# GpSimd's elementwise products of a state-space scan and of a windowed filter, each issued as four smaller instructions

## The chip, the cores and the metric

One Trainium2 chip, all 8 cores. Each core runs the same program on two of the batch's 16 images and writes its own part of the output; the cores exchange nothing. The metric is the device time of the slowest core in microseconds (us), the median of the runs of a kernel.

## What is computed

Input x is (16, 96, 32, 32) in float32. Four blocks follow one another, each on a group-normalised x and each added to x:

```
x = x + L0(gn(x))   # per-channel likelihood: small nets of 1-3-3-3-1 units, tanh, sigmoid
x = x + L1(gn(x))   # long convolution with a 55x55 implicit kernel, by Fourier transforms
x = x + L2(gn(x))   # selective state-space layer on the 1024 pixels as a sequence
x = x + L3(gn(x))   # 5x5 involution: filters computed per pixel, 8 heads
```

The last two are what the change touches. L2 has 192 inner channels with 16 states each; for time step t

```
dA = exp(d_t[..., None] * A)
h = dA * h + (d_t * u_t)[..., None] * B_t[:, None, :]
y_t = einsum('bdn,bn->bd', h, C_t)
```

L3 multiplies, for each of the 25 taps of a 5x5 window, the shifted pixels by that tap's filter (one value per pixel and head, 12 channels share it) and adds the 25 products.

## The kernel before, in words

**The scan.** (Channel, state) rows are laid out 128 at a time: 8 channels by 16 states, 1024 time steps along the row. An image has 24 such tiles (NSCAN), so a core has 48, and tile q of an image passes through these steps, each on an engine of its own:

1. SyncE loads `du` (d times u, from DRAM, each channel's row copied to its 16 states) into one of RING = 9 buffers `hs`, up to four steps ahead of tile q's turn (L1425). A buffer comes free when a group of three tiles has been summed on TensorE.
2. GpSimd multiplies it in place by B (`inflow`, L1342): 128x1024, both operands in SBUF. This is the inflow product.
3. TensorE spreads d over the states (L1685), ScalarE takes the exponential in PSUM (L1829).
4. VectorE runs the recurrence (`scan_tile`, L2013). One of its operands is in PSUM.
5. The states are multiplied by C (`times_c`, L1358): by VectorE, with the states in PSUM, or for tiles 4, 13, 19 of the first image and 4, 9, 19 of the second (POOL_HC) by GpSimd, with the states in SBUF.
6. TensorE sums over the states, three tiles at a time (`ysum`, L1570), after a lag of four steps (YLAG).

**Around it.** The program of every engine is written out as `turn(b, ...)` with a loop over steps q = 0 to 23, so the order of work is fixed by hand: at each step q there is a tile of image b and, beside it, some of the next image's preparation (`front`) or of the image before's L3 (`tail`). Turn 0 scans image 0, turn 1 scans image 1 and does image 0's taps, turn 2 does image 1's taps without a scan. On VectorE the preparation holds a chain of products on 96x1024 tiles in SBUF (L2038, L2044, L2050, L2055, L2060) and, once, the addition of L1's output to image 1 (L2143).

**The taps.** `tap_product` (L1302) is 128 pixels by 8 rows of 96 channels (128x768), both operands in SBUF. For image 0, ten even-numbered taps (0 to 18) go to VectorE and fifteen (POOL_TAPS: odd ones up to 19, and 20 to 24) to GpSimd. TensorE adds each product into PSUM by a multiplication with the identity (L1666), in the order of the taps and in its own program's order:

```
TAPS_AT = [[13 + n * 11 // 20 for n in range(20)] + [NSCAN + q for q in (0, 3, 3, 5, 7)], [10] * 8 + [11] * 17]
...
for n in taps_of(b - 2, NSCAN + q - 1) if b >= 2 else []:
    add_tap(b - 2, n)
...
if tail and q == (3 * (ROUNDS - 1) + YLAG) % NSCAN:
    ysum(b - 1, ROUNDS - 1)
```

So in turn 2 TensorE adds tap 19 at step 0, tap 20 at step 1, and behind tap 20, in the same step, comes the last `ysum` of image 1, from which everything that is left of image 1 follows. The products rotate through NP = 7 buffers `tapped`. Image 1's taps are all VectorE's.

GpSimd's own order within a step is: inflow of tile q, then the product with C of tile q - 2 if it is GpSimd's, then its taps of that step. Each of these counts on a semaphore that other engines wait for.

Of the kernel before, what the change touches and what calls it, by code (L numbers as in the profile page):

```python
# [26 lines left out]
ALU = mybir.AluOpType  # L27
# [3 lines left out]
BATCH, C, H, W = 16, 96, 32, 32  # L31
B = BATCH // CORES
L = H * W
# [42 lines left out]
HEADS = 8  # L76
TAPS = K5 * K5
# [3 lines left out]
SB = H // RB  # L81
# [987 lines left out]
NP = 7  # L1069
# [60 lines left out]
def stage_c(nc, env, I, D, out):  # L1130

    with ExitStack() as ctx:
        early, late = Arena(env["early"]), Arena(env["late"])

        def sem(name):
            return ctx.enter_context(nc.semaphore(name))
# [18 lines left out]
        u, gate1, bst, cst = [], [], [], []  # L1155
# [13 lines left out]
        xs = late.take([128, K5, SH, C])  # L1169
        fs = late.take([128, SB, TAPS * HEADS])  # L1170
        tapped = [late.take([128, SB * C]) for i in range(NP)]
# [37 lines left out]
        s_dbu = Signal(sem("dbu_done"), NSCAN)  # L1209
        s_h = Signal(sem("scan_done"), NSCAN)  # L1210
        s_hc = [Signal(sem("hc_done_dve")), Signal(sem("hc_done_pool"))]
# [6 lines left out]
        s_mul = [Signal(sem("tap_product_dve")), Signal(sem("tap_product_pool"))]  # L1218
# [17 lines left out]
        def wait(eng, signal, turn, n):  # L1236

            value = signal.at(turn, n)
            if value > 0:
                eng.wait_ge(signal.sem, value)  # L1240
# [28 lines left out]
        def on_pool(d, n):  # L1269

            return n in POOL_TAPS[d]
# [23 lines left out]
                e, m = divmod(m, TAPS)  # L1295
                eng.wait_ge(s_add.sem, tap_count(e, m if summed(e, m) else m + 1, summed))

        def tap_product(engine, d, n):

            di, dj = TAP_ORDER[n]  # L1300
            k = di * K5 + dj
            return engine.tensor_tensor(  # L1302
                tapped[(d * TAPS + n) % NP][:].rearrange("p (s h g) -> p s h g", s=SB, h=HEADS),
                xs[:, dj, di:di + SB, :].rearrange("p s (h g) -> p s h g", h=HEADS),
                fs[:, :, k * HEADS:(k + 1) * HEADS].unsqueeze(3).broadcast_to([128, SB, HEADS, C // HEADS]), ALU.mult)

        def steps_at(steps, q):

# [2 lines left out]
        def taps_of(d, on):  # L1311

            return [n for n in range(TAPS) if TAPS_AT[d][n] == on]
# [9 lines left out]
        def wait_operands(eng, d, n):  # L1323

            wait(eng, s_fs, d, 4)
            dj = TAP_ORDER[n][1]
            if dj == HALO:
                wait(eng, s_xs, d, 3)
            else:
                wait(eng, s_shift[dj], d, s_shift[dj].per)  # L1330
            wait_tap_free(eng, d, n)

        def tile(img, q):

            return hs[(img * NSCAN + q) % RING]

        def inflow(eng, engine, b, par, q):

            turn, slot = divmod(b * NSCAN + q, RING)
            wait(eng, s_bc, b, s_bc.per)  # L1340
            eng.wait_ge(s_du[slot], 16 * (turn + 1))
            engine.tensor_tensor(tile(b, q)[:], tile(b, q)[:], bst[par][:], ALU.mult).then_inc(s_dbu.sem, 1)  # L1342

        def state(img, q):

            return tile(img, q) if q in POOL_HC[img] else pd[q % 2]
# [8 lines left out]
        def times_c(eng, engine, img, par, q, k):  # L1355

            wait(eng, s_h, img, q + 1)
            engine.tensor_tensor(tile(img, q)[:], state(img, q)[:], cst[par][:], ALU.mult).then_inc(s_hc[k].sem, 1)  # L1358

        def sums_out(eng, copy, d, k):  # L1360

# [5 lines left out]
        def turns(eng, turn):  # L1367

            use = BankUse(True, True, False, [0] * SPARE, spare, join=True)
            turn(0, use, front=True, scan=True)  # L1370
            for b in range(1, B):
                use = BankUse(b < B - 1, True, True, use.after(), spare)
                turn(b, use, front=b < B - 1, scan=True, tail=True)

            use = BankUse(False, False, True, use.after(), [pd[0][:, 0:HALF], pd[0][:, HALF:L]])
            turn(B, use, tail=True)
# [512 lines left out]
        @block.gpsimd  # L1889
        def _(p):  # L1890
            nc.gpsimd.memset(eps[:], EPS).then_inc(ready, 1)
            nc.gpsimd.memset(seq_dt[:, 0:KCONV - 1], 0.0).then_inc(ready, 1)
            nc.gpsimd.memset(ones[:], 1.0).then_inc(ready, 1)
            for w in range(2):

                nc.gpsimd.memset(env["prod"][1][w][:, :, :, NF:FPAD], 0.0).then_inc(s_pad, 1)
            p.wait_ge(ready, 3)

            def turn(b, use, front=False, scan=False, tail=False):
                par = b % 2  # L1900
                for q in range(NSCAN):
                    if scan:
                        inflow(p, nc.gpsimd, b, par, q)
                        if q - 2 in POOL_HC[b]:
                            times_c(p, nc.gpsimd, b, par, q - 2, 1)
                    for d, step in ((b - 2, NSCAN + q), (b - 1, q)):
                        for n in taps_of(d, step) if tail and d >= 0 else []:
                            if on_pool(d, n):
                                wait_operands(p, d, n)
                                tap_product(nc.gpsimd, d, n).then_inc(s_mul[1].sem, 1)  # L1910


            turns(p, turn)

        @block.vector
        def _(v):
# [86 lines left out]
            def turn(b, use, front=False, scan=False, tail=False):  # L2003
# [69 lines left out]
                for q in range(NSCAN):  # L2073
# [12 lines left out]
                    if q < HLAG and tail:  # L2086
                        times_c(v, nc.vector, d, 1 - par, NSCAN + q - HLAG, 0)
# [263 lines left out]
```

## Time and profile before

| | us |
|---|---|
| median of 3 runs | 501.27 |
| the runs | 501.77, 501.27, 498.68 |
| the profiled execution | 502.18 |
| its span on the slowest core, core 1 | 500.4 |
| spans of all eight cores | 491.5 to 500.4 |
| core 1: VectorE busy | 391.7 |
| core 1: GpSimd busy | 161.9 |

The profiled execution took 1.8 us more than its slowest core's span from first to last instruction. Times in the rows below are microseconds from the start of core 1's span. The engines are called PE (TensorE), PEld (its weight loads), DVE (VectorE), ACT (ScalarE), POOL (GpSimd) and SP (SyncE, which issues the DMAs). On core 1 the scans run from 217.7 to 442.0 us.

### The profile page before, as it was taken

What the parts mean: (1) busy time and instruction counts of PE and PEld (TensorE: products, weight loads), DVE (VectorE), ACT (ScalarE), POOL (GpSimd) and SP (SyncE); (2) the same over time, 40 slices, a digit from 0 to 9 for tenths busy, and PEclk for the clock granted to TensorE, in tenths of its full rate; (3) what the DMA queues carried; (4) which work ended last, traced back from release to release, by engine and by line L of the source; (5) the groups of instructions that cost most, each with busy time, mean ns of one, the idle gap of its engine ahead of it and who ended that gap; (6) DMA issues with size and microseconds to landing.
All of it is one profiled execution on the core that took longest, in us unless ns stands there. A gap on an engine that the chain in (4) does not pass through costs nothing.

```text
span 500.4 us, 4212 instructions; the slowest of 8 cores (491.5 to 500.4 us)
## 1 busy us (share of the span) xinstructions
PE 369.6 (74%) x1354; PEld 160.3 (32%) x1354; DVE 391.7 (78%) x464; ACT 214.7 (43%) x281; POOL 161.9 (32%) x97
## 2 busy tenths in 40 slices
PE   1418999878795986676498862769557979868976
PEld 1107533223232421222133211213135435325543
DVE  3766676869876405779998999779999999954994
ACT  3253688956311426155825882265842122301000
POOL 0460000000100000073656656083845893940000
PEclk9855899979977597686879976658757898989999
DMA  4770050400000003693278581592576960000700
GB/s 83 160 164 3 0 137 22 114 2 0 0 0 3 1 0 83 158 233 94 65 191 224 138 195 46 116 255 72 155 190 160 244 159 3 1 0 8 207 5 31
DMA packets 17342, 46.52 MB, mean 93 GB/s; under 512 B 5115, under 2 KB 6841, under 8 KB 17197
## 3 DMA queue, kind: packets, MB, share of 16 engines
q1 hardware_dynamic: 17321, 46.26, 38.3%
q8 instruction: 11, 0.18, 0.2%
q14 instruction: 10, 0.08, 0.1%
HBM read 30.45 MB, written 2.62 MB: 66 GB/s over the span
## 4 chain that ended last, share of the span: by engine, by line
DVE 31%; PE 21%; issue 8%; ACT 4%; DMA 3%; SPq 1%; POOL 0%; DVEq 0%; ACTq 0%; POOLq 0%
DVE delta_rows L2013 12%; DVE late L1302 6%; PE spare L1520 3%; PE ysum L1570 3%; PE spare L1581 3%; DVE late L1358 3%; PE ysum L1666 2%; DMA late<-du_scratch 2%; PE delta_rows L1685 2%; DVE late L2013 2%; ACT delta_rows L1829 1%; PE delta_rows L153 1%; DMA late<-late 1%; PE spare L1666 1%; PE delta_rows L1529 1%
## 5 line engine op out<-in xcount | busy, mean ns | idle before, releaser
L1342 POOL TENSOR_TENSOR late<-late,early 128x1024 f32<-128x1024 f32 x48 | 101.9, 2135 | 85.7 <-DMA late<-du_scratch 84.8
L2013 DVE TENSOR_TENSOR_SCAN delta_rows<-delta_rows,late 128x1024 f32<-128x1024 f32 x42 | 96.1, 2287 | 8.2 <-POOL late L1342 5.1
L1829 ACT ACTIVATE delta_rows<-delta_rows,w_nega 128x1024 f32<-128x1024 f32 x48 | 52.1, 1086 | 112.4 <-PE delta_rows L1685 112.3
L1685 PE MATMUL delta_rows<-dstk,w_sel 96*128 96x512 f32 x96 | 45.7, 562 | 45.7 <-DVE late L1358 40.0
L1358 DVE TENSOR_TENSOR late<-delta_rows,early 128x1024 f32<-128x1024 f32 x42 | 51.4, 1223 | 1.3
L1570 PE MATMUL ysum<-late,w_ysel 128*32 128x512 f32 x192 | 43.6, 817 | 2.9 <-DVE late L1358 2.9
L1685 PEld LDWEIGHTS delta_rows<-dstk,w_sel 96*128 96x128 f32 x96 | 18.6, 226 | 79.0 <-DVE late L1358 49.3
L1302 DVE TENSOR_TENSOR late<-late 128x768 f32<-128x768 f32 x35 | 40.0, 1183 | 0.0
L1666 PE MATMUL spare<-late,w_eye 128*128 128x384 f32 x100 | 36.7, 509 | 3.5 <-DVE late L1302 3.4
L1358 POOL TENSOR_TENSOR late<-late,early 128x1024 f32<-128x1024 f32 x6 | 15.3, 2551 | 50.1 <-DVE late L2013 50.1
L589 DVE SCALAR_TENSOR_TENSOR early<-early,late,h 96x512 f32<-96x512 f32 x24 | 17.7, 737 | 16.1 <-ACT early L816 15.9
L902 PE MATMUL h<-early,late 128*96 128x512 f32 x48 | 28.8, 685 | 0.6 <-DVE late L578 0.6
L1666 PE MATMUL ysum<-late,w_eye 128*128 128x384 f32 x76 | 26.0, 493 | 4.0 <-DVE late L2071 4.0
L909 PE MATMUL h<-early,late 96*96 96x512 f32 x48 | 26.2, 628 | 2.6 <-DVE early L589 2.6
L1302 POOL TENSOR_TENSOR late<-late 128x768 f32<-128x768 f32 x15 | 25.1, 1687 | 5.2 <-DVE late L2118 5.2
L769 POOL TENSOR_TENSOR late<-late 96x1 f32<-96x1 f32 x4 | 2.2, 554 | 74.1 <-DVE late L641 74.1
L1666 PEld LDWEIGHTS spare<-late,w_eye 128*128 128x128 f32 x100 | 19.3, 198 | 17.5 <-DVE late L1302 6.0
L816 ACT ACTIVATE early<-h,late 96x512 f32<-96x512 f32 x24 | 16.3, 680 | 15.5 <-PE h L902 15.3
L597 DVE SCALAR_TENSOR_TENSOR late<-t,late,h 96x512 f32<-96x512 f32 x24 | 17.7, 739 | 2.4 <-ACT t L823 2.3
L823 ACT ACTIVATE t<-h,late 96x512 f32<-96x512 f32 x24 | 16.3, 680 | 6.5 <-PE h L909 6.1
L1666 PEld LDWEIGHTS ysum<-late,w_eye 128*128 128x128 f32 x76 | 14.0, 190 | 15.6 <-DVE late L2071 7.1
L1520 PE MATMUL spare<-early,w_wconv 96*96 96x512 f32 x32 | 17.4, 707 | 0.0
(266 smaller groups left out, 623.2 us busy)
## 6 DMA issues: line engine op xcount, KB each, us to landing
late<-du_scratch SPq DMA_DIRECT2D x48, 512.0 KB, 8.6
dstk<-early SPq DMA_DIRECT2D x16, 192.0 KB, 3.8
early<-late SPq DMA_DIRECT2D x21, 128.0 KB, 2.4
late<-late SPq DMA_DIRECT2D x4, 567.0 KB
early<-bc_scratch SPq DMA_DIRECT2D x4, 512.0 KB, 6.9
late<-late SPq DMA_DIRECT2D x4, 504.0 KB, 5.2
du_scratch<-early SPq DMA_DIRECT2D x4, 384.0 KB, 3.0
late<-late SPq DMA_DIRECT2D x2, 697.5 KB, 7.0
```

Source lines behind the costliest of these rows:

```text
L589: nc.vector.scalar_tensor_tensor(out=u2[k % 2][:], in0=t2[k % 2][:], scalar=env["tanh_f"][:, 3 + s:4 + s], in1=h2[k % 2][0:C], op0=ALU.mul ...
L902: nc.tensor.matmul(h2[k % 2][0:C], env["w2"][:, s, :], tin[par][side][:, s, half(h)], start=True, stop=True).then_inc(s_h2.sem, 1)
L909: nc.tensor.matmul(h3[k % 2][:], env["w3"][:, s, :], u2[k % 2][:], start=True, stop=True).then_inc(s_h3.sem, 1)
L1302: return engine.tensor_tensor(tapped[(d * TAPS + n) % NP][:].rearrange("p (s h g) -> p s h g", s=SB, h=HEADS), xs[:, dj, di:di + SB, :].re ...
L1342: engine.tensor_tensor(tile(b, q)[:], tile(b, q)[:], bst[par][:], ALU.mult).then_inc(s_dbu.sem, 1)
L1358: engine.tensor_tensor(tile(img, q)[:], state(img, q)[:], cst[par][:], ALU.mult).then_inc(s_hc[k].sem, 1)
L1520: mm = nc.tensor.matmul(spare[c][0:DC, :], env["wconv"][:, k, c * DC:c * DC + DC], seq[:, h * HALF + k:h * HALF + k + HALF], start=(k == 0 ...
L1570: mm = nc.tensor.matmul(py[p, half(h)], env["ysel"][:, g % 4, :], tile(b, 3 * r + i)[:, half(h)], start=False, stop=(g % 4 == 3))
L1666: mm = nc.tensor.matmul(inv_sum(d, k), env["eye128"][:], tapped[(d * TAPS + n) % NP][:, k * SB * C // 2:(k + 1) * SB * C // 2], start=Fals ...
L1685: mm = nc.tensor.matmul(pd[q % 2][:, half(h)], sel, dstk[j][:, half(h)], start=True, stop=True)
L1829: nc.scalar.activation(pd[q % 2][:], pd[q % 2][:], ACT.Exp, scale=env["nega"][:, c * NG + g:c * NG + g + 1]).then_inc(s_da.sem, 1)
L2013: nc.vector.tensor_tensor_scan(state(img, q)[:], pd[q % 2][:], tile(img, q)[:], 0.0, ALU.mult, ALU.add).then_inc(s_h.sem, 1)
```

## The change

GpSimd's inflow products and its products with C are issued as four instructions of 256 columns each, and its tap products as four of two rows of 96 channels (192 columns). Only the last of the four counts on the semaphore, and all waits stand ahead of the first. VectorE's products with C (k = 0) and VectorE's taps (parts = 1) stay whole. GpSimd's 69 instructions of this kind in the scan become 276; no other engine's program changes.

```diff
-        def tap_product(engine, d, n):
+        def tap_product(engine, d, n, parts=1):
 
             di, dj = TAP_ORDER[n]
             k = di * K5 + dj
-            return engine.tensor_tensor(
-                tapped[(d * TAPS + n) % NP][:].rearrange("p (s h g) -> p s h g", s=SB, h=HEADS),
-                xs[:, dj, di:di + SB, :].rearrange("p s (h g) -> p s h g", h=HEADS),
-                fs[:, :, k * HEADS:(k + 1) * HEADS].unsqueeze(3).broadcast_to([128, SB, HEADS, C // HEADS]), ALU.mult)
+            rows = SB // parts
+            for s in range(0, SB, rows):
+                last = engine.tensor_tensor(
+                    tapped[(d * TAPS + n) % NP][:].rearrange("p (s h g) -> p s h g", s=SB, h=HEADS)[:, s:s + rows],
+                    xs[:, dj, di + s:di + s + rows, :].rearrange("p s (h g) -> p s h g", h=HEADS),
+                    fs[:, s:s + rows, k * HEADS:(k + 1) * HEADS].unsqueeze(3).broadcast_to([128, rows, HEADS, C // HEADS]), ALU.mult)
+            return last
...
-            engine.tensor_tensor(tile(b, q)[:], tile(b, q)[:], bst[par][:], ALU.mult).then_inc(s_dbu.sem, 1)
+            for part in quarters():
+                last = engine.tensor_tensor(tile(b, q)[:, part], tile(b, q)[:, part], bst[par][:, part], ALU.mult)
+            last.then_inc(s_dbu.sem, 1)
+
+        def quarters():
+
+            return [slice(i * L // 4, (i + 1) * L // 4) for i in range(4)]
...
-            engine.tensor_tensor(tile(img, q)[:], state(img, q)[:], cst[par][:], ALU.mult).then_inc(s_hc[k].sem, 1)
+            for part in quarters() if k else (slice(0, L),):
+                last = engine.tensor_tensor(tile(img, q)[:, part], state(img, q)[:, part], cst[par][:, part], ALU.mult)
+            last.then_inc(s_hc[k].sem, 1)
...
-                                tap_product(nc.gpsimd, d, n).then_inc(s_mul[1].sem, 1)
+                                tap_product(nc.gpsimd, d, n, 4).then_inc(s_mul[1].sem, 1)
```

GpSimd's row of instructions where image 0's first taps lie between the inflow products of image 1's tiles 14 to 17 (L1302 is a tap, L1342 an inflow product; the waits in brackets are those that stand ahead of a row):

```order
L1302 TENSOR_TENSOR late<-late 128x768 [waits pixels_done,filters_done]
L1342 TENSOR_TENSOR late<-late,early 128x1024 [waits du3_loaded,bc_spread]
L1302 TENSOR_TENSOR late<-late 128x768 [waits shifted1,filters_done]
L1342 TENSOR_TENSOR late<-late,early 128x1024 [waits du4_loaded,bc_spread]
L1302 TENSOR_TENSOR late<-late 128x768 [waits tap_added,shifted1,filters_done]
```

The same place in the changed kernel, where the lines are L1304 and L1346:

```order
L1304 TENSOR_TENSOR late<-late 128x192 [waits pixels_done,filters_done]
L1304 TENSOR_TENSOR late<-late 128x192 x3
L1346 TENSOR_TENSOR late<-late,early 128x256 [waits du3_loaded,bc_spread]
L1346 TENSOR_TENSOR late<-late,early 128x256 x3
L1304 TENSOR_TENSOR late<-late 128x192 [waits shifted1,filters_done]
L1304 TENSOR_TENSOR late<-late 128x192 x3
L1346 TENSOR_TENSOR late<-late,early 128x256 [waits du4_loaded,bc_spread]
L1346 TENSOR_TENSOR late<-late,early 128x256 x3
```

The order of the products is the same; each is now one quarter with the waits and three behind it that wait for nothing.

## Rows read from the trace of the kernel before

**Rows 1.** Stretch 385 to 443.4: length; busy PE, PEld, DVE, ACT, POOL; clock, DMA.

```profile
385.00:443.40 58.40, 50.44 (x177) 25.37 (x176) 57.85 (x34) 13.25 (x12) 48.38 (x26) 0.91 0.40 98
```

**Rows 2.** VectorE's groups of 212 to 443.4: busy, mean ns, idle before.

```profile
L1302 DVE TENSOR_TENSOR late<-late 128x768 f32<-128x768 f32 x10 | 17.6, 1763 | 0.0
L2055 DVE TENSOR_TENSOR early<-early 96x1024 f32<-96x1024 f32 x3 | 8.7, 2903 | 0.1
```

**Rows 3.** GpSimd's largest group of 212 to 443.4.

```profile
L1342 POOL TENSOR_TENSOR late<-late,early 128x1024 f32<-128x1024 f32 x48 | 101.9, 2135 | 85.7 <-DMA late<-du_scratch 84.8 <-issue 0.4
```

**Rows 4.** Timeline, two places of the scan: start, duration, instruction.

```profile
225.89 3.06 DVE L2143 TENSOR_TENSOR x<-x,early 96x1024 f32<-96x1024 f32 x1
...
303.65 1.20 DVE L2050 TENSOR_TENSOR early<-early 96x1024 f32<-96x1024 f32 x1
303.81 2.90 POOL L1358 TENSOR_TENSOR late<-late,early 128x1024 f32<-128x1024 f32 x1 [8.20 <-DVE late L2013]
304.88 2.90 DVE L2055 TENSOR_TENSOR early<-early 96x1024 f32<-96x1024 f32 x1
```

**Rows 5.** Timeline of VectorE's and GpSimd's products, 402 to 415.

```profile
402.54 1.50 POOL L1302 TENSOR_TENSOR late<-late 128x768 f32<-128x768 f32 x1
404.00 2.00 POOL L1342 TENSOR_TENSOR late<-late,early 128x1024 f32<-128x1024 f32 x1
404.10 2.71 DVE L1302 TENSOR_TENSOR late<-late 128x768 f32<-128x768 f32 x1
405.95 2.71 POOL L1342 TENSOR_TENSOR late<-late,early 128x1024 f32<-128x1024 f32 x1
...
410.19 2.71 DVE L1302 TENSOR_TENSOR late<-late 128x768 f32<-128x768 f32 x1
...
412.05 2.21 POOL L1302 TENSOR_TENSOR late<-late 128x768 f32<-128x768 f32 x1
```

**Rows 6.** Timeline of VectorE, 392 to 435: four more of its taps.

```profile
392.71 2.21 DVE L1302 TENSOR_TENSOR late<-late 128x768 f32<-128x768 f32 x1
...
399.43 1.28 DVE L1302 TENSOR_TENSOR late<-late 128x768 f32<-128x768 f32 x1
...
416.28 0.95 DVE L1302 TENSOR_TENSOR late<-late 128x768 f32<-128x768 f32 x1
...
434.09 2.22 DVE L1302 TENSOR_TENSOR late<-late 128x768 f32<-128x768 f32 x1
```

**Rows 7.** The chain that ended last, one of its VectorE taps.

```profile
428.00 2.70 DVE late L1302
```

**Rows 8.** Timeline of the weights' preparation, 34 to 40.

```profile
34.20 0.64 DVE L562 TENSOR_SCALAR early<-early 128x400 f32<-128x400 f32 x1
34.57 0.71 POOL L784 TENSOR_TENSOR w_wconv<-early 96x192 f32<-96x192 f32 x1
34.87 0.84 DVE L567 SCALAR_TENSOR_TENSOR early<-early 128x400 f32<-128x400 f32 x1
35.24 0.91 POOL L784 TENSOR_TENSOR w_wconv<-early 96x192 f32<-96x192 f32 x1
...
36.62 0.84 DVE L567 SCALAR_TENSOR_TENSOR early<-early 128x400 f32<-128x400 f32 x1
37.00 0.52 POOL L785 TENSOR_TENSOR w_bdt<-w_perd 96x2 f32<-96x2 f32 x1
...
39.33 0.56 DVE L567 SCALAR_TENSOR_TENSOR early<-early 128x384 f32<-128x384 f32 x1
```

**Rows 9.** Timeline of GpSimd at 87: a subtraction that ran by itself.

```profile
86.94 1.27 POOL L514 TENSOR_TENSOR late<-late 96x512 f32<-96x512 f32 x1 [25.31 <-ACT late L837]
```

**Rows 10.** Timeline: scan of tile 25, GpSimd's tap 20, the last ysum.

```profile
331.46 2.30 DVE L2013 TENSOR_TENSOR_SCAN delta_rows<-delta_rows,late 128x1024 f32<-128x1024 f32 x1 [0.61 <-POOL late L1342]
...
435.45 2.21 POOL L1302 TENSOR_TENSOR late<-late 128x768 f32<-128x768 f32 x1
...
443.38 3.60 PE L1570 MATMUL ysum<-late,w_ysel 128*32 128x512 f32 x12 [2.88 <-DVE late L1358]
```

## The prediction, made before the changed kernel ran

> **What bounds the kernel now.** I read the busy shares first, then the table of stretches, the chain that ended last, and last the timeline, instruction by instruction, where VectorE and GpSimd both work. In the last stretch of the scan, 385 to 443.4, VectorE is busy 57.85 of 58.4 us and GpSimd 48.38 [rows 1]: VectorE sets the pace there, and GpSimd has 10 us to spare. The groups say that VectorE loses part of that time inside its own instructions: its taps average 1.76 us and L2055 2.90 us [rows 2], though the same tap also runs in 0.95 us, at 416.28 [rows 6] and L2050, of the same shape as L2055, in 1.20 [rows 4].
>
> The timeline says why. VectorE's tap at 404.10 starts 0.10 after a GpSimd product that ends at 406.00, and itself ends at 406.81, 0.81 behind it. The next GpSimd product starts at 405.95 and takes 2.71 in place of 2.00: it now waits for VectorE [rows 5]. In these rows, two instructions that each read two tensors in SBUF exclude one another for the whole of an instruction. L2055 behind L2050 is the same case: GpSimd's product with C got in between the two and held L2055 up by 2.90 - 1.20 = 1.70 [rows 4]. The scan and VectorE's products with C read one operand from PSUM and keep their times.
>
> What VectorE lost so on core 1: L2143 3.06 - 1.20 = 1.86 [rows 4]; L2055 3 x 1.70 = 5.1 [rows 2]; its taps 17.6 - 10 x 0.94 = 8.2 [rows 2] (six of the ten waited: 1.77 at 404, 410 and 428, 1.28 at 393 and 434, 0.34 at 399 [rows 5 to 7]). Together 15.2. The tap at 428.00 lies on the chain with all of its 2.70 [rows 7]; the others, L2143 and L2055 lie on it too, but for one tap's part, so nearly all of this is on the path. That is the most that shorter GpSimd instructions could give back, if they cost GpSimd nothing.
>
> **What a quarter costs GpSimd.** No row shows a 256-column product or a 192-column tap. Back to back, whole products start 1.95 apart (404.00 to 405.95), whole taps 1.46 (402.54 to 404.00) [rows 5]. From the end of the VectorE instruction that it waited for, GpSimd needs 406.81 to 408.66 = 1.85 for 1024 columns, and 412.90 to 414.26 = 1.36 for 768 [rows 5]; so 0.10 of the spacing lies before the exclusive part. L784, 192 columns, issued four times in a row without waits in between, needs 34.84 to 35.28 = 0.44, so about 0.54 alone. L785, 2 columns, needs 37.46 to 37.52 = 0.06, so about 0.16 alone [rows 8].
>
> With 0.16 fixed, a tap quarter costs (1.46 + 3 x 0.16) / 4 = 0.48 and a product quarter (1.95 + 0.48) / 4 = 0.61. With the 192-column row, a tap quarter costs 0.54 and a product quarter, on the line between 192 and 1024 columns, 0.65. The other ends: nothing fixed gives 0.365 and 0.49; and L514, 512 columns in 1.27 [rows 9], against 1024 in 2.00 gives 0.5 fixed and (1.46 + 1.5) / 4 = 0.74 and 0.86. I take 0.53 and 0.63, between the two rows of [rows 8] and nearer the one of the same size: each product grows from 1.95 to 2.52, each tap from 1.46 to 2.12.
>
> One rule of the Trainium skill speaks against the change: its page GPSIMD Engine Reference, section 7 (Performance pitfalls for Q7 kernels), counts about 102 cycles for each small read command, not overlapped with the one before. An estimate from that page, at two commands an instruction and 1.2 GHz, is 0.17 us for each extra instruction, and the sum below would then end about 6 us under the time before. The 2-column row agrees with it (0.16), the 192-column row asks for a little more.
>
> **What it gives VectorE.** A VectorE instruction that meets a running product waits for a quarter. Behind L2050, L2055 waits for the quarter's exclusive part, 0.63 - 0.10 = 0.53 in place of 1.85: 1.32 less, three times, 4.0. L2143, which came at the start of a product, saves about 1.4. Before the last stretch this is 5.4. Against it stands one place where the scan waits for the inflow product itself, tile 25 at 331.46 [rows 10]: 0.57 more. Elsewhere in the first 385 us inflow products are ready several us before their scan and wait for their loads (84.8 us of idle [rows 3]), so their growth of 0.57 is hidden there. **Net before 385: 4.8 gained.**
>
> In the last stretch the six waits of 8.2 in total shrink to about 0.45 each behind a product and 0.35 behind a tap, 2.3 in all, and the other four taps meet a GpSimd that is now hardly ever idle, 0.3 each: 8.2 - 2.3 - 1.2 = 4.7. If VectorE still set the pace, the stretch from GpSimd's first tap (385.06) to the last ysum (443.38 [rows 10]) would fall from 58.3 to 53.6.
>
> **What is late next: GpSimd.** The last ysum stands in TensorE's program behind the addition of tap 20, which is GpSimd's. Until the end of that tap (435.45 + 2.21 = 437.66 [rows 10]) GpSimd does 11 taps, 10 inflow products and 1 product with C. Before: 11 x 1.46 + 11 x 1.95 = 37.5, waits for VectorE 5, idle 10. After: 11 x 2.12 + 11 x 2.52 = 51.0. All ten VectorE taps now meet it, at 0.71 each (2.71 - 2.00 [rows 5]): 7.1. Tap 20's addition with what lies around it: 1.5. Sum 59.6, with no idle time left. That is above VectorE's 53.6 and above the 58.3 of before: **the stretch gets 1.3 longer**, and the last ysum waits for GpSimd, not for VectorE's last product with C. After the ysum no wait between the two engines is left: taps 21 to 24 of GpSimd end 8 us later, VectorE's next taps and TensorE's additions of 21 to 24 come behind 451.
>
> **Sum.** -4.8 + 1.3 = -3.5: the profiled 502.2 becomes 498.7. The median stood 0.9 under the profiled execution, so I predict **497.7** against 501.27. The waits of the other cores are the same instructions, so I let core 1 stand for all.
>
> **The rivals.**
>
> *Cheap quarters.* At 0.16 fixed the last stretch is 11 x 1.94 + 11 x 2.43 + 8.6 = 56.7, a gain of 1.6; with less, VectorE sets 53.6, and the whole gain is 4.7 + 4.8 to 5.4 = 10. Time 491 to 495. For it: the 2-column row, and that taps of 768 columns and products of 1024 lie on a line through nearly zero. Against it: the 192-column row. Chance 0.28.
>
> *GpSimd becomes the bound by more.* This is the one that ends slower. It costs 66 extra instructions in the last stretch, each at the fixed cost h, so the stretch is 46.1 + 66 h. It eats all of the gain of 4.8 from h = 0.26 on, and makes the kernel 1% slower from 0.33 on. At L514's 0.5 the stretch is 79 and the time 517; at 0.35 it is 69 and the time 507. Against it: 192 columns in 0.44 from the lock's release leave no room for 0.5. For it: L514, and that taps read an operand repeated over 12 channels, which no small instruction of the trace does. Chance 0.14.
>
> *The lock is not handed over between quarters that wait for nothing.* VectorE would then wait for four quarters, 2.5 in place of 2.0, and lose about 0.5 at each of 12 meetings: with the GpSimd stretch about 508. Against it: L567 at 34.87 ran between two L784 that have no wait between them, and took 0.84 in place of 0.56 [rows 8]. Chance 0.04.
>
> *Nothing to see.* The DMA of image 1's first loads or the granted clock takes back what the first 385 us give. Time 500 to 503. Chance 0.10.
>
> **How the numbers follow.** The forecast, fixed costs of 0.17 to 0.25 and 495 to 501, has 0.44. A measurement of this kernel can tell about 1%, 5 us, from no change: 496.3 is the border, which lies inside the forecast. Faster by over 1%: 0.28 and a third of the forecast, 0.42. Slower by over 1%: most of the two slower rivals, 0.15. Within 1%: 0.43. The range leaves out the dear end of GpSimd's bound and the lock that is kept, and a little of the cheap end: 490.5 to 506.
>
> **What the changed profile would show.** VectorE's taps in the last stretch near 1.3 us on average and L2055 near 1.6. The quarters back to back 0.63 apart for 256 columns and 0.53 for 192. GpSimd busy nearly all of the last stretch, with TensorE waiting for its taps 15, 17, 19 or 20, and the last ysum released by tap 20. I am wrong if quarters start under 0.58 or over 0.70 apart, if GpSimd still has idle time there, or if VectorE's waits do not shrink at all.

## The result, and the profile after

| | before | changed |
|---|---|---|
| median of the runs beside one another | 501.70 (6 runs) | 495.56 (6 runs) |
| ratio, 95% interval | | 0.989 (0.986 to 0.992) |
| profiled execution | 502.18 | 496.34 |
| span of the slowest core | 500.4 (core 1) | 494.5 (core 4) |

The kernel is 1.1% faster, and 495.56 lies 2.1 under the forecast of 497.7, inside the range. Measured again as `changed_again`, it gave 0.988 (0.983 to 0.992). Medians here are of the executions that were not slowed by a lower granted clock on some cores. The parts do not agree with the forecast as well as the sum. The next table holds the span of each kernel's profile cut at the same events, as the mean of the eight cores.

| stage | before | changed | difference |
|---|---|---|---|
| start to scan of tile 0 | 215.96 | 215.62 | -0.3 |
| scan of tile 0 to 24 | 107.19 | 105.47 | -1.7 |
| scan of tile 24 to GpSimd's first tap | 57.42 | 58.29 | +0.9 |
| last stretch: first tap to last ysum | 58.07 | 55.90 | -2.2 |
| last ysum to the end | 57.03 | 55.33 | -1.7 |

I had written -4.8 for the second and third rows together, +1.3 for the last stretch and nothing for the tail. They measured -0.8, -2.2 and -1.7 in this pair of profiles.

The last stretch in the table of stretches (core 4; length; busy PE, PEld, DVE, ACT, POOL; clock, DMA) answers to [rows 1]:

```profile
383.40:439.20 55.80, 50.21 (x174) 25.68 (x173) 51.29 (x34) 13.25 (x12) 55.74 (x92) 0.91 0.44 105
```

GpSimd is now busy all of it (55.74 of 55.80, 48.38 before) and VectorE has 4.5 us to spare. The groups of 212 to 439.2 answer to [rows 2] and [rows 3]:

```profile
L1304 DVE TENSOR_TENSOR late<-late 128x768 f32<-128x768 f32 x10 | 10.9, 1086 | 0.0
L2049 DVE SCALAR_TENSOR_TENSOR early<-early 96x1024 f32<-96x1024 f32 x3 | 5.1, 1710 | 0.0
L2066 DVE TENSOR_TENSOR early<-early 96x1024 f32<-96x1024 f32 x3 | 4.6, 1544 | 0.1
...
L1346 POOL TENSOR_TENSOR late<-late,early 128x256 f32<-128x256 f32 x192 | 124.1, 681 | 68.5 <-DMA late<-du_scratch 68.5
```

VectorE's taps fell from 1763 ns to 1086, near their 0.94 alone, and L2066 (the old L2055) from 2903 to 1544. L2049, the old L2038, takes 1710 in the mean though 1.20 is its time alone: this is new. The timeline shows an orderly meeting first, then two others (core 4, rows between left out):

```profile
395.32 3.14 POOL L1346 TENSOR_TENSOR late<-late,early 128x256 f32<-128x256 f32 x4
...
396.89 1.07 DVE L1304 TENSOR_TENSOR late<-late 128x768 f32<-128x768 f32 x1
...
398.42 1.93 POOL L1304 TENSOR_TENSOR late<-late 128x192 f32<-128x192 f32 x4
```

```profile
225.87 4.22 POOL L1346 TENSOR_TENSOR late<-late,early 128x256 f32<-128x256 f32 x7
...
226.57 4.61 DVE L2154 TENSOR_TENSOR x<-x,early 96x1024 f32<-96x1024 f32 x1
...
336.63 4.81 POOL L1346 TENSOR_TENSOR late<-late,early 128x256 f32<-128x256 f32 x8
...
337.60 2.29 DVE L2024 TENSOR_TENSOR_SCAN delta_rows<-delta_rows,late 128x1024 f32<-128x1024 f32 x1
...
339.80 2.72 DVE L2049 SCALAR_TENSOR_TENSOR early<-early 96x1024 f32<-96x1024 f32 x1
```

Four quarters without a wait take 2.42 us, so quarters start 0.60 apart (192 columns: 1.92, 0.47 apart). In the first fence the four take 3.14: VectorE's tap came in after a quarter, as meant, and waited 0.13. In the second, L2154 (the old L2143) started 0.70 into a run of quarters, took 4.61 in place of 1.20 and ended 1.09 behind the last of them: it was let in only at the sixth end of a quarter, which was the end of the run. L2049 was let in at the third, when the run ended at 341.44. That happened to L2049 on all eight cores (1.5 us each) and to L2154 on two (3.4 each). All 80 meetings of VectorE's taps were handed over at the first end.

The end of the last stretch, from the timeline and from the chain that ended last (start, duration, what):

```profile
426.50 3.14 POOL L1346 TENSOR_TENSOR late<-late,early 128x256 f32<-128x256 f32 x4
...
429.67 2.30 DVE L2024 TENSOR_TENSOR_SCAN delta_rows<-delta_rows,late 128x1024 f32<-128x1024 f32 x1 [1.72 <-POOL late L1346]
```

```profile
433.64 2.60 PE spare L1677 x8
436.24 1.45 POOL late L1304 x3
437.69 0.04 issue
437.73 1.56 PE spare L1677 x4
439.29 1.88 PE ysum L1581 x12
```

The second to last scan waits 1.72 for GpSimd's inflow product, and the last ysum follows TensorE's addition of GpSimd's tap 20. Before, it waited 2.88 for VectorE [rows 10].

The tail. Before, on core 1 (the stretches ahead of the last ysum, its first 3.4 us, and after), then the changed kernel on core 4:

```profile
438.00:443.40 5.40, 2.52 (x11) 1.19 (x10) 5.16 (x4) 0.00 (x0) 5.40 (x4) 1.00 0.00 0
443.40:446.80 3.40, 3.40 (x12) 0.63 (x12) 0.00 (x0) 0.00 (x0) 0.10 (x1) 0.50 0.00 0
446.80:450.00 3.20, 1.78 (x7) 0.73 (x5) 1.22 (x1) 0.00 (x0) 0.00 (x0) 1.00 0.00 0
```

```profile
433.00:439.20 6.20, 5.99 (x18) 3.15 (x18) 3.75 (x3) 2.37 (x2) 6.20 (x14) 1.00 0.00 0
439.20:446.00 6.80, 5.37 (x21) 1.80 (x21) 1.91 (x2) 0.00 (x0) 6.02 (x13) 1.00 0.00 0
```

Before, TensorE worked 2.52 of the 5.4 us ahead of the ysum and stood idle for the last 2.88 of them, and the granted clock then stood at 0.50, the lower of its two levels (1.2 and 2.4 GHz), so the ysum took 3.60. Changed, TensorE worked 5.99 of 6.2, the clock stayed at 1.00 and the ysum took 1.92. The tail was 56.6 or longer on seven of eight cores before, and 55.3 on all eight after.

### The profile page after: what moved, and what is told of

It reads as the page before. It is cut to its first block, busy times and chain, and to the rows that moved or that the text cites. A ratio compares the mean times of both kernels' runs of the same rounds, so it can differ in the third digit from the quotient of the medians.

```text
span 494.5 us, 4419 instructions; the slowest of 8 cores (485.7 to 494.5 us)
## 1 busy us (share of the span) xinstructions
PE 368.6 (75%) x1354; PEld 161.3 (33%) x1354; DVE 385.0 (78%) x464; ACT 214.7 (43%) x281; POOL 193.8 (39%) x304
## 4 chain that ended last, share of the span: by engine, by line
PE 26%; DVE 25%; issue 6%; ACT 4%; DMA 2%; POOL 2%; SPq 1%; DVEq 0%; ACTq 0%; POOLq 0%
DVE delta_rows L2024 9%; PE spare L1677 5%; PE spare L1531 3%; PE ysum L1581 3%; PE spare L1592 3%; DVE late L1304 3%; DVE late L1368 3%; PE ysum L1677 3%; PE delta_rows L1696 2%; DMA late<-du_scratch 2%; DVE late L2024 1%; ACT delta_rows L1840 1%; DVE early L2049 1%; PE delta_rows L153 1%; DVE x L2154 1%
## 5 line engine op out<-in xcount | busy, mean ns | idle before, releaser
L1346 POOL TENSOR_TENSOR late<-late,early 128x256 f32<-128x256 f32 x192 | 124.1, 681 | 68.5 <-DMA late<-du_scratch 68.5
L1696 PE MATMUL delta_rows<-dstk,w_sel 96*128 96x512 f32 x96 | 46.5, 572 | 40.9 <-DVE late L1368 33.5
L1696 PEld LDWEIGHTS delta_rows<-dstk,w_sel 96*128 96x128 f32 x96 | 18.8, 230 | 72.1 <-DVE late L1368 43.5
L1581 PE MATMUL ysum<-late,w_ysel 128*32 128x512 f32 x192 | 40.5, 764 | 0.0
L1368 POOL TENSOR_TENSOR late<-late,early 128x256 f32<-128x256 f32 x24 | 20.9, 901 | 38.9 <-DVE late L2024 38.9
L1304 DVE TENSOR_TENSOR late<-late 128x768 f32<-128x768 f32 x35 | 33.2, 990 | 0.0
L1304 POOL TENSOR_TENSOR late<-late 128x192 f32<-128x192 f32 x60 | 29.4, 518 | 2.9 <-DVE late L2129 2.9
L816 ACT ACTIVATE early<-h,late 96x512 f32<-96x512 f32 x24 | 16.3, 678 | 15.5 <-PE h L902 15.3
L1677 PEld LDWEIGHTS ysum<-late,w_eye 128*128 128x128 f32 x76 | 13.9, 190 | 15.6 <-DVE late L2082 7.1
L514 POOL TENSOR_TENSOR late<-late 96x512 f32<-96x512 f32 x2 | 2.5, 1268 | 40.7 <-ACT late L837 40.7
```

What stands on the lines that cost most here:

```text
L1304: last = engine.tensor_tensor(tapped[(d * TAPS + n) % NP][:].rearrange("p (s h g) -> p s h g", s=SB, h=HEADS)[:, s:s + rows], xs[:, dj, di ...
L1346: last = engine.tensor_tensor(tile(b, q)[:, part], tile(b, q)[:, part], bst[par][:, part], ALU.mult)
L1368: last = engine.tensor_tensor(tile(img, q)[:, part], state(img, q)[:, part], cst[par][:, part], ALU.mult)
L1581: mm = nc.tensor.matmul(py[p, half(h)], env["ysel"][:, g % 4, :], tile(b, 3 * r + i)[:, half(h)], start=False, stop=(g % 4 == 3))
L1677: mm = nc.tensor.matmul(inv_sum(d, k), env["eye128"][:], tapped[(d * TAPS + n) % NP][:, k * SB * C // 2:(k + 1) * SB * C // 2], start=Fals ...
L1696: mm = nc.tensor.matmul(pd[q % 2][:, half(h)], sel, dstk[j][:, half(h)], start=True, stop=True)
```

## The experiments

All ratios are to runs of the kernel before on the same chip. A meeting is a VectorE product with two tensors in SBUF that starts while a GpSimd product runs. "Kept out" counts meetings in which it did not get in at the first end of a GpSimd instruction; "lost" is what all meetings cost VectorE, in us, and the last column is the part of it in the ten taps ahead of the last ysum. These columns and the last stretch are means of the eight cores of one profile. The runs came from several chips, so kernels are compared by their ratios.

| kernel | median | ratio (95%) | last stretch | kept out | lost | of it, ten taps |
|---|---|---|---|---|---|---|
| before | 501.70 | 1 | 58.07 | 0 of 12.9 | 14.9 | 7.97 |
| changed | 495.56 | 0.989 (0.986 to 0.992) | 55.90 | 1.25 of 17.0 | 5.3 | 1.45 |
| taps_only | 494.85 | 0.987 (0.984 to 0.991) | 53.40 | 0 of 14.8 | 10.5 | 3.22 |
| products_only | 492.35 | 0.982 (0.979 to 0.986) | 52.78 | 1.38 of 16.0 | 6.2 | 2.69 |
| halves | 492.72 | 0.983 (0.979 to 0.987) | 51.96 | 0 of 15.9 | 5.5 | 1.70 |
| eighths | 522.41 | 1.040 (1.034 to 1.046) | 68.37 | 7.5 of 20.0 | 25.4 | 9.30 |
| eighths_with_waits | 522.07 | 1.044 (1.038 to 1.050) | 68.37 | 7.4 of 19.9 | 24.1 | 8.51 |
| halves_c_in_quarters | 491.05 | 0.982 (0.977 to 0.986) | 52.27 | 0 of 15.9 | 4.4 | 2.18 |
| first_tap_in_quarters | 502.16 | 1.004 (1.001 to 1.007) | 58.78 | 0 of 12.6 | 15.5 | 8.68 |
| pe_kept_at_work | 500.50 | 0.999 (0.996 to 1.002) | 58.43 | 0 of 12.5 | 15.6 | 8.32 |
| tap19_on_vectore | 496.16 | 0.990 (0.986 to 0.993) | 55.35 | 1.0 of 17.9 | 4.5 | 1.50 |
| quarters_in_last_stretch | 496.56 | 0.990 (0.987 to 0.993) | 55.93 | 0 of 16.5 | 5.1 | 1.47 |
| changed_again | 495.52 | 0.988 (0.983 to 0.992) | 55.79 | 1.0 of 16.6 | 4.4 | 1.43 |
| halves_c_again | 490.78 | 0.977 (0.972 to 0.981) | 52.35 | 0 of 15.9 | 4.2 | 2.26 |

**One part alone.** The edits are against the changed kernel.

```diff
 taps_only
-            for part in quarters():
+            for part in (slice(0, L),):
...
-            for part in quarters() if k else (slice(0, L),):
+            for part in (slice(0, L),):
 products_only
-                                tap_product(nc.gpsimd, d, n, 4).then_inc(s_mul[1].sem, 1)
+                                tap_product(nc.gpsimd, d, n).then_inc(s_mul[1].sem, 1)
```

> Only GpSimd's taps are issued in four; inflow products and products with C stay whole. If the gain came from VectorE's shorter waits behind the long products (1.77 us each before, three of its ten taps, and three L2055), most of it goes: these waits stay, only those behind a tap shrink by about 0.9 each, and the 33 extra tap instructions up to tap 20 at 0.145 us take 4.8 us of GpSimd's idle time. The last stretch is then about 57 (58.1 before, 55.9 changed), everything ahead of it as before, and the time 499 to 501. If instead what counts is that TensorE is kept at work until the last ysum (the granted clock), the tail from the last ysum to the end stays at 55.3 only if TensorE again waits for GpSimd's taps, not for VectorE; with VectorE late it goes back to 57.

> Inflow products and products with C in four, GpSimd's taps whole. By the theory of the long products, this keeps the gain and saves the price of the tap quarters: GpSimd's last stretch is 46.1 + 33 x 0.145 = 50.9, no bound any more, VectorE waits some 0.9 more behind each of the two or three whole taps it meets, and the last stretch is 54 to 55.5 (55.9 in the changed kernel). VectorE is then the last ahead of the ysum, and TensorE waits for it. Time 494 to 496. The rival, that the taps' quarters bring the gain, gives 498 to 500. By the clock theory the tail is 57 and not 55.3 if TensorE idles for 2 us or more ahead of the last ysum.

products_only came out under its band, at 492.35: the quarters of the taps cost more than they bring. taps_only missed, 53.40 where I had 57, and 494.85 where I had 499 to 501. The waits behind whole inflow products, which I took as fixed, shrank too (ten taps lost 3.22 in place of 7.97). My reading is that shorter waits move the next meeting; no run tests that by itself. Either part alone removes most of what the ten taps lost, and both together add 66 instructions to GpSimd, which then sets the pace.

The table gives a rule. Where GpSimd is not the bound, the last stretch less what the ten taps lost is 50.1 (before), 50.2, 50.1, 50.3, 50.1, 50.1 and 50.1 (pe_kept_at_work). So VectorE's pace is 50.1 plus its waits: 51.5 for the changed kernel. GpSimd's pace by the prediction's 46.1 + 66 h, with the measured h = 0.145, is 55.7. Measured 55.9: against VectorE's pace of 51.5 the extra instructions took 4.4 us of the gain back.

**Other sizes.**

```diff
 halves (eighths: 8 for 2)
-            return [slice(i * L // 4, (i + 1) * L // 4) for i in range(4)]
+            return [slice(i * L // 2, (i + 1) * L // 2) for i in range(2)]
...
-                                tap_product(nc.gpsimd, d, n, 4).then_inc(s_mul[1].sem, 1)
+                                tap_product(nc.gpsimd, d, n, 2).then_inc(s_mul[1].sem, 1)
```

> All of GpSimd's products in two. At 0.145 us an extra instruction GpSimd's last stretch is 46.1 + 22 x 0.145 = 49.3: no bound. VectorE waits for a half, 0.9 behind a product and 0.7 behind a tap where a whole one cost 1.77 and 1.28, so its last stretch is 58.1 - 4 = 54 to 55.5. Ahead of it L2055 waits 0.9 in place of 0.4 (three times), and L2049's new wait of 1.5 goes or shrinks. Time 494 to 497: as good as quarters. If the waits, not the count of instructions, still decided, halves would lie midway, at 498.

> All of GpSimd's products in eight. If GpSimd's count of instructions is the bound of the last stretch, at 0.145 us each beyond the first, it is 46.1 + 154 x 0.145 = 68.4 us, 12.5 more than with quarters, and the time is 508 to 510. If VectorE's waits decided, the stretch would stay at 55.5 to 56 and the time at 495. The spacing of eighths should be 1.95/8 + 0.127 = 0.37 (128 columns) and 1.46/8 + 0.127 = 0.31 (96 columns).

halves went under its band: VectorE lost 1.70 in its taps, hardly more than with quarters. In eighths the stretch is 68.37, as counted (68.4), with GpSimd busy in all of it:

```profile
397.00:465.50 68.50, 53.55 (x181) 25.70 (x180) 57.22 (x34) 12.58 (x12) 68.50 (x183) 0.86 0.32 78
```

The total missed by 12 us, and the cause is ahead of the last stretch: scan 0 to 8 took 43.2 (39.1 with quarters), 16 to 24 39.5 (37.0), 24 to 32 47.0 (42.0). VectorE was kept out in 7.5 of 20 meetings a core and lost 23.5 us in them. One such tap, on core 5:

```profile
423.24 5.96 POOL L1346 TENSOR_TENSOR late<-late,early 128x128 f32<-128x128 f32 x16
...
424.34 6.38 DVE L1304 TENSOR_TENSOR late<-late 128x768 f32<-128x768 f32 x1
```

It waited 5.44 and was let in at the sixteenth end of an eighth. With whole products and with halves no meeting was missed; with quarters about one in fourteen, with eighths three in eight. I had given the kept lock 0.04, priced it at four quarters a time and called 508. It is real, it can last over many more instructions, and it hits some meetings.

Which meetings it hits with quarters is not spread by chance. In the four kernels with quartered inflow products from the first tile on (changed, changed_again, products_only, tap19_on_vectore) the third L2049 was kept out on all 32 cores, L2154 on five, and none of the 96 meetings of L2066 and the 323 of taps was missed. And 36 of these 37 misses lasted until GpSimd's run of instructions ended (the other, an L2154, was let in at the second end). With eighths most ended inside a run.

**Does a wait ahead of each piece let VectorE in?**

```diff
 eighths_with_waits, against eighths
             for part in quarters():
+                eng.wait_ge(s_du[slot], 16 * (turn + 1))
...
             for part in quarters() if k else (slice(0, L),):
+                wait(eng, s_h, img, q + 1)
...
             for s in range(0, SB, rows):
+                ahead()
...
-                                tap_product(nc.gpsimd, d, n, 8).then_inc(s_mul[1].sem, 1)
+                                tap_product(nc.gpsimd, d, n, 8, lambda: wait(p, s_fs, d, 4)).then_inc(s_mul[1].sem, 1)
```

> The kernel with eighths, with a wait on a condition that already holds ahead of every one of GpSimd's eighths, not only ahead of each first one. With eighths, VectorE was not let in at the first end of an instruction in 7.5 of 20 meetings on a core and lost 23.5 us in them, up to 6.9 us in one. If that is because quarters and eighths that wait for nothing follow one another without a gap, the waits open the gap: hardly any meeting is missed, VectorE's loss falls from 25.4 to 4 or less, the stages from scan 0 to scan 32 come back to 39, 29, 37 and 42, and the time is 508 to 514. If a meeting is missed by chance of timing and not for want of a gap, the misses stay at 5 or more a core and the time at 520 or more. A wait could also cost GpSimd time: then eighths start more than 0.37 us apart and the last stretch is over 68.4.

Nothing changed: 7.4 missed meetings a core, 522.07 (two runs), the same 68.37. A missed hand-over is not for want of a wait on a condition that already holds, and such waits cost nothing that shows.

**Is it the phase of one meeting?**

```diff
 first_tap_in_quarters, against before (tap_product as in the change)
-                                tap_product(nc.gpsimd, d, n).then_inc(s_mul[1].sem, 1)
+                                tap_product(nc.gpsimd, d, n, 4 if n == 1 else 1).then_inc(s_mul[1].sem, 1)
```

> The kernel before, with GpSimd's tap 1 alone in four instructions, so that GpSimd is 0.43 us later once, at the start of the last stretch. With taps in quarters and whole inflow products VectorE's waits behind these whole products fell too, from three of 1.77 to one of 1.25 and 0.23 to 0.45 elsewhere, which shorter taps do not explain by themselves. If it is the phase in which the two engines meet that decides, this one shift changes the waits of VectorE's taps by 1 us or more in sum (8.0 before) and the last stretch as much, to below 57 or above 59. If the length of GpSimd's instructions decides, the waits stay at 7.6 to 8.0 and the stretch at 58.

Ten taps lost 8.68, 0.7 more than before, and the stretch was 58.78. That lies between the two accounts. pe_kept_at_work, below, has GpSimd's program of before in that stretch and lost 8.32 there, so half of the 0.7 comes without any shift. One shift does not bring what shorter instructions bring; that many shifts together play no part is not shown.

**The clock in the tail.**

```diff
 pe_kept_at_work, against before
+                        if not scan:
+                            wait_rows_free(t, b - 1, NSCAN - 2)
+                            for i in range(8):
+                                nc.tensor.matmul(pd[0][:, half(i % 2)], env["sel"][:, 0, :], dstk[0][:, half(i % 2)], start=True, stop=True)
                         ysum(b - 1, ROUNDS - 1)
```

> The kernel before, with eight matmuls added on TensorE ahead of the last ysum, where it otherwise waits 2.88 us for VectorE; their result is read by nobody. If the 1.7 us that the changed kernel gains between the last ysum and the end (57.03 to 55.33, mean of 8 cores) come from the granted clock, which fell to 0.5 there after this idle time, the tail is 55.3 to 55.7 here too on most cores, with the last ysum at 1.92 us and not 3.60, everything ahead unchanged, and the time 1.0 to 1.7 below before: 500. If they come from something else in the change (GpSimd's taps 21 to 24, the phase), the tail stays at 57.

On core 5 of that kernel (timeline, TensorE):

```profile
440.72 2.31 PE L1703 MATMUL delta_rows<-dstk,w_sel 96*128 96x512 f32 x8
444.06 1.92 PE L1570 MATMUL ysum<-late,w_ysel 128*32 128x512 f32 x12 [1.03 <-DVE late L1358]
```

And first_tap_in_quarters on core 0, with the idle time of the kernel before:

```profile
436.06 1.92 PE L1573 MATMUL ysum<-late,w_ysel 128*32 128x512 f32 x12 [2.88 <-DVE late L1361]
```

With the added matmuls TensorE idled 1.03 ahead of the last ysum, the ysum took 1.92 on all eight cores, and the tail's mean fell from 57.03 to 55.87. It stayed over 56 on three cores, and there the granted clock fell to 0.50 at another place, 17 us behind the ysum. The time cannot tell (0.999, 0.996 to 1.002, where 1.0 to 1.7 us is 0.2 to 0.3%): the stretch itself was 0.4 longer and the slowest core was one of the three.

The idle time is not enough by itself. The two kernels that idle 2.88 ahead of the last ysum had the lower clock at that ysum on nine of sixteen cores, seven in the profile of before and two in that of first_tap_in_quarters. The twelve profiles that idle 1.03 or less, the changed kernel's two among them, had it on none of 96. So the 1.7 us are the clock's, and closing the idle time is what the change did for them; but before's profile, with seven of eight, shows more of this gain than the nine of sixteen would give.

**Taking work off GpSimd.**

```diff
 tap19_on_vectore
-POOL_TAPS = [(1, 3, 5, 7, 9, 11, 13, 15, 17, 19, 20, 21, 22, 23, 24), ()]
+POOL_TAPS = [(1, 3, 5, 7, 9, 11, 13, 15, 17, 20, 21, 22, 23, 24), ()]
```

> The changed kernel with tap 19 computed by VectorE, whole, in place of GpSimd in four. If GpSimd's row of instructions is what the last ysum waits for, as the count says (46.1 + 66 x 0.145 = 55.7), it loses one tap of four quarters, 1.88 us, ahead of tap 20, and the last stretch falls from 55.9 to 54.0 although VectorE, the busiest engine of the stretch, gets 0.94 us more to do: VectorE's own bound is 50.1 + 0.94 + 1.5 to 2 of waits = 52.8. Time 493 to 494. If VectorE were the bound, the stretch would grow to 56.8 to 57 and the time to 496.5.

The stretch fell by 0.55 and not by 1.9. The timeline of core 4 says why:

```profile
428.40 2.30 DVE L2024 TENSOR_TENSOR_SCAN delta_rows<-delta_rows,late 128x1024 f32<-128x1024 f32 x1 [1.72 <-POOL late L1346]
...
436.63 1.23 DVE L1368 TENSOR_TENSOR late<-delta_rows,early 128x1024 f32<-128x1024 f32 x1
...
438.16 1.92 PE L1581 MATMUL ysum<-late,w_ysel 128*32 128x512 f32 x12
```

Tap 19 lies behind the last inflow product. The scan of the second to last tile still waits 1.72 for its inflow product. Behind it come its product with C, TensorE's L1696 and ScalarE's exponential, for which the last scan waits 1.44, and VectorE's last product with C, which ends 0.3 ahead of the ysum. So GpSimd binds twice: by tap 20, and almost as late by the inflow products that stand behind its taps.

**Quarters only at the end.**

```diff
 quarters_in_last_stretch
-            for part in quarters():
+            for part in quarters() if b and q >= 13 else (slice(0, L),):
```

> The changed kernel with whole inflow products up to tile 12 of image 1; from tile 13 on, and for all taps and products with C, quarters. The last stretch should be that of the changed kernel, 55.9. Ahead of it, L2049's wait of 1.5 us behind quarters goes, and with it the place where tile 25's larger product holds the scan: scan 24 to 32 falls from 42.0 to 40.5 or less. Scan 0 to 8 goes either way: L2143 waits for what is left of a whole product, 0 to 1.9, in place of 0.1 to 0.5 on six cores and 3.4 on two: 38.6 to 39.5 in the mean (39.1 changed). If quarters ahead of the last stretch gave nothing in sum, as the stages say, the time is that of the changed kernel less 1 to 1.5: 494 to 495. If they gave the 4.8 us of the prediction, it would be 498 to 500.

The last stretch was 55.93, as expected, and the time, 496.56, lies between the two accounts. Scan 24 to 32 fell from 42.0 to 41.0, half a microsecond less than I expected; scan 0 to 8 rose from 39.1 to 41.3, outside the 38.6 to 39.5 that I had, where L2154 and L2071 again met whole products. From scan 0 to the first tap the times are 164.6 (before), 163.8 (changed) and 164.3 (this), so the pair gives 0.5 us for the quarters of the inflow products there. But kernels with one and the same program up to the first tap differ by 1.5 us in that stage (162.3 to 163.8), so that it is a gain at all rests on little.

**A version that beats the changed kernel.** No meeting is missed with halves, and GpSimd's products with C, which L2066 meets three times, start just as VectorE lets go, and were handed over every time.

```diff
 halves_c_in_quarters, against halves
-        def quarters():
+        def quarters(n=2):
...
-            for part in quarters() if k else (slice(0, L),):
+            for part in quarters(4) if k else (slice(0, L),):
```

> Inflow products and taps in halves, GpSimd's products with C in quarters. L2055 then waits 0.34 and not 0.79 (three times), the other meetings are as with halves and none is missed, since the products with C start behind a wait. GpSimd's last stretch is 46.1 + 24 x 0.145 = 49.6, VectorE's 50.1 and its waits: 52. Expected 1.0 to 1.3 below halves: 491 to 492. If the scans behind L2055 wait for something else (ScalarE's exponential), the 1.35 us are not seen and the time is that of halves, 492.7.

> The changed kernel itself, on the same chip as halves with C in quarters, to tell the two apart. Expected 0.989 of before, 495 to 496.5.

> Halves with GpSimd's products with C in quarters, once more beside the changed kernel. By the stages (last stretch 52.3 against 55.9, scan 0 to the first tap 161.8 against 163.8) it is 5.6 us faster than the changed kernel: 490 to 491, 0.978 to 0.981 of before. If the two do not differ by over 3 us, the stages of one profile each mislead.

The rows of core 0 (the last stretch, and L2066):

```profile
382.70:435.10 52.40, 48.61 (x175) 23.89 (x176) 51.09 (x34) 12.72 (x12) 49.31 (x50) 0.94 0.45 107
```

```profile
L2066 DVE TENSOR_TENSOR early<-early 96x1024 f32<-96x1024 f32 x3 | 4.6, 1543 | 0.1
...
L2049 DVE SCALAR_TENSOR_TENSOR early<-early 96x1024 f32<-96x1024 f32 x3 | 4.2, 1396 | 0.0
```

VectorE is the busier engine again (51.09 of 52.40). Scan 0 to the first tap is 161.8 and the stretch 52.3. Beside the changed kernel on one chip: 490.78 against 495.52, 0.977 (0.972 to 0.981) against 0.988 (0.983 to 0.992), 4.7 us apart where I had 5.6. That it beats plain halves is not shown: 0.982 and 0.983, with intervals that overlap almost wholly.

## Why the prediction came out where it did

**The exclusion, and what it cost before: right in size, but read from one core.** VectorE lost 14.9 us a core, where I had 15.2. But I let core 1 stand for all. L2143's 1.86 [rows 4] was 0.40 in the mean of eight cores, so its predicted gain of 1.4 was not there to be had: it lost 1.08 with quarters and 0.20 in the second profile. L2060 (now L2071) lost 1.38 a core before (0.97 on core 1), which I had not counted, and 0.18 after. So 14.9 near 15.2 has some luck in it: one term was too large and one was missing.

**What a quarter costs: mis-sized.** I took 0.63 and 0.53 apart. They start 0.60 and 0.47 apart: (0.60 x 4 - 1.95) / 3 = 0.15 and (0.47 x 4 - 1.46) / 3 = 0.14, so h is 0.145. The 2-column row (0.16 [rows 8]) was the better guide than the 192-column row. The estimate of 0.17 from the Trainium skill, GPSIMD Engine Reference, section 7, is nearer to what was measured than the value I chose.

**Net before 385, "4.8 gained": this step failed.** It gained 0.8 in this pair of profiles. The kernels that share a program up to the first tap show how far one profile can be trusted. From scan 0 to there, the changed program took 163.8, 162.8, 162.3 and 163.8 (changed, products_only, tap19_on_vectore, changed_again), the old one 164.6, 165.3, 165.0 and 165.3 (before, taps_only, first_tap_in_quarters, pe_kept_at_work): 1.9 gained in the mean, still less than half of the forecast.

The items are those of the pair. L2055 gave what it should: 5.10 a core fell to 1.02, 4.1 gained for 4.0 predicted. L2060 gave 1.2 more. Against that stand, in means of eight cores: L2038's new wait of 1.5; L2143's 0.7; the scans' longer wait for their inflow product, 0.4 (I had 0.57); and other VectorE instructions that now meet a GpSimd still at work on its longer row. Some of these have one tensor input, as the subtraction L2033 and the two copies behind the scan of tile 31; L2025 and L2026 have two, but of a single column:

```profile
357.78 0.27 DVE L2025 TENSOR_TENSOR early<-early 96x1 f32<-96x1 f32 x1
358.08 0.21 DVE L2026 SCALAR_TENSOR_TENSOR early<-early 96x1 f32<-96x1 f32 x1
...
366.96 0.81 DVE L2033 TENSOR_SCALAR late<-late,early 96x1024 f32<-96x1024 f32 x1
...
367.81 0.26 DVE L2111 COPY late<-late 96x192 f32<-96x192 f32 x1
367.98 0.25 DVE L2112 COPY late<-late 96x192 f32<-96x192 f32 x1
```

```profile
356.02 0.54 DVE L2036 TENSOR_TENSOR early<-early 96x1 f32<-96x1 f32 x1
356.59 0.56 DVE L2037 SCALAR_TENSOR_TENSOR early<-early 96x1 f32<-96x1 f32 x1
...
365.31 1.06 DVE L2044 TENSOR_SCALAR late<-late,early 96x1024 f32<-96x1024 f32 x1
...
366.41 0.57 DVE L2122 COPY late<-late 96x192 f32<-96x192 f32 x1
366.91 0.69 DVE L2123 COPY late<-late 96x192 f32<-96x192 f32 x1
```

The first fence is before (core 1), the second changed (core 4), where GpSimd's quarters lie beside them: 0.8 more for the two copies, 0.25 for the subtraction ahead of them (now L2044), and 0.6 for the two of a single column (now L2036 and L2037). By the Trainium skill, SBUF — State Buffer, section "Who interferes with whom", a copy can contend with GpSimd as well as a product with two inputs; here the trace agrees, and my premise, "two instructions that each read two tensors in SBUF", had left it out.

In scan 24 to 32 VectorE's instructions changed by +1.5 (L2049), +0.8 (copies), +0.6 (L2036, L2037), +0.25 (L2044), -1.4 (L2066) and -0.8 (L2071), in all +0.9, and its waits for GpSimd's inflow product by +0.4; the stage itself is +1.0. Over both stages the items are -4.1 and -1.2 against +1.5, +0.7, +0.8, +0.6, +0.5 (the subtraction comes twice) and +0.4: 0.8 gained, as the stages show. That they meet so closely is in part luck, as 0.9 and 0.4 against 1.0 show.

The Trainium skill's page SBUF — State Buffer states in the same section that the order of issue decides who blocks. The handed-over meetings agree. L2154's 4.61 does not: VectorE waited behind six GpSimd quarters, five of which started after it.

**The last stretch, "1.3 longer": mechanism right, sizes off.** GpSimd became the bound, TensorE waited for its taps, the last ysum was released by tap 20, and GpSimd had no idle time left. With quarters 0.63 and 0.53 apart the sum gave 59.6; with 0.145 for each extra instruction it gives 55.7, and 55.9 was measured. So the stretch got shorter where I had it longer, and the term that did it is the price of a quarter. The bound of VectorE, 53.6, was too high too: its taps lost 1.45 and not 3.5 (51.5).

**The last ysum and after, "no wait left": not foreseen.** It gave -1.7, by the granted clock. The lower clock was there to be removed on seven cores of before's profile and on only two of the other kernel with the same idle time, so the size is partly luck.

So the total came near by luck, since errors of opposite sign cancelled: 4.0 us of gain too much ahead of 385, against 3.5 too little in the last stretch and 1.7 in the tail. Of the rivals, cheap quarters (56.7, 0.28) describes the last stretch best, though not the time: it had 491 to 495. The kept lock (0.04) is there as well, at one meeting in fourteen.

## What to carry to other kernels

When two engines exclude one another, cut the instructions of the waiting one's rival only until the waits are short against its own work: here halves did nearly all that quarters did (5.5 us lost a core against 5.3), at 22 extra instructions in the last stretch in place of 66. Count what the cuts add on the engine that is cut, and compare that sum with the other engine's pace, since the larger one is the stage. Check a stall on every core before you price it, and look at several profiles of the same program before you explain a microsecond.

## What the hardware showed that I had not expected

- GpSimd can keep VectorE waiting behind many back-to-back instructions: 3 and 6 quarters, up to 21 eighths (7.7 us in one L2071). It happened in 0 of all meetings with whole products and halves, 1.25 of 17 with quarters, 7.5 of 20 with eighths. A wait ahead of each piece did not help. With quarters 32 of 37 misses fell at one place, the third L2049, on every core, and 36 of 37 lasted until GpSimd's run ended. What decides is open: with quarters, two meetings of L2154 that each began 0.31 us ahead of the next end went different ways (0.18 us of wait in the changed kernel, 3.17 in products_only).
- A VectorE copy of 192 columns within SBUF takes 0.26 alone and 0.57 to 0.69 beside GpSimd's quarters. An instruction on a single column (L2026, now L2037) goes from 0.21 to 0.56.
- With 2.88 us of idle time on TensorE ahead of the last ysum, the granted clock was 0.50 at that ysum on nine of sixteen cores; with 1.03 us or less, on none of 96.
- A GpSimd product costs 0.14 to 0.15 us for each further piece, the same at 2, 4 and 8 pieces: back to back, inflow products start 1.05, 0.60 and 0.37 apart, taps 0.80, 0.47 and 0.31. The last stretch of eighths agrees (46.1 + 154 x 0.145 = 68.4, measured 68.37).
